# Reordered slots around the gated rounds and a second buffer for squares, in a six-layer local-attention and feed-forward kernel

### What is the reference?

```python
x = x + 0.5 * ffn_ref(layernorm(x))     # x is (4, 512, 128), float32
x = x + attn_ref(layernorm(x))          # softmax over a head axis of size 1
x = x + 0.5 * ffn_ref(layernorm(x))

def ffn_ref(x):                         # DEPTH 6, HEADS 16, DIM_HEAD 64, WINDOW 32
    for i in range(6):
        x = attn_layer(shift_tokens(x), Wqkv[i], q_scale[i], k_scale[i], Wo[i]) + x
        x = ffn_layer(shift_tokens(x), ln_g[i], ln_b[i], W1[i], b1[i], W2[i], b2[i]) + x
    return x

def attn_layer(x, Wqkv, qs, ksc, Wo):
    q, k, v = heads(x @ Wqkv)
    q, k = l2norm(q) * qs, l2norm(k) * ksc
    q, k = rotary(q, scale), rotary(k, 1 / scale)
    return local_attention(q, k, v) @ Wo    # 32 queries see 64 keys, scale 8, softmax

def ffn_layer(x, g, bln, W1, b1, W2, b2):   # 128 -> 2 x 341 -> 128
    hg = layernorm(x) * g + bln
    a, gate = split(hg @ W1 + b1)
    return a * gelu(gate) @ W2 + b2
```

### Which lines change?

Four things are changed. (1) In the gated projection the second and third of the three result buffers swap: step 1 now writes `tr1` and waits for the weights of attention (`pt_ready`), and step 2 writes `tr0` and waits for the addition of the attention output (`y_added`). The transposes of queries in the next slot then wait for the last gated step and not for the last but one. (2) In the slot after a gated one, ScalarE places the mask and copies the attention output out of PSUM before the exponentials; before, the copy came after exponentials, mask, squares and first guess. (3) VectorE adds the feed-forward result at the end of the slot of the down projection, after the sums of squares and ahead of the attention output's addition; before, it did so in the next slot. In that slot the sums of squares also move ahead of the attention output's addition. (4) The squares have two buffers, and ScalarE waits for the sums of one unit earlier.

```diff
--- before.py
+++ after.py
@@ -105,7 +105,7 @@
         xs = sb("xs", [P, SEQ])
         xs_hi = [sb(f"xs_hi{i}", [P, SEQ], F32R) for i in range(2)]
         xs_lo = [sb(f"xs_lo{i}", [P, SEQ], F32R) for i in range(2)]
-        sq = sb("sq", [P, 2 * UH, DH])
+        sq = [sb(f"sq{h}", [P, 2 * UH, DH]) for h in range(2)]
 
 
         rotated = sb("rotated", [P, 4, 2, UH, DH])
@@ -161,8 +161,8 @@
         o_ps = of_ps[:, :, 0:HS]
         f_ps = of_ps[:, :, HS:SEQ]
         wide = [tr0[:, :], tr1[:, :], s_ps[:, 0, :], s_ps[:, 1, :]]
-        gated_up = [f_ps[:, 0, :], tr0[:, 0:HS], tr1[:, 0:HS]]
-        gated_gate = [f_ps[:, 1, :], tr0[:, HS:SEQ], tr1[:, HS:SEQ]]
+        gated_up = [f_ps[:, 0, :], tr1[:, 0:HS], tr0[:, 0:HS]]
+        gated_gate = [f_ps[:, 1, :], tr1[:, HS:SEQ], tr0[:, HS:SEQ]]
 
         consts_in = sem("consts_in")
         consts_ready = sem("consts_ready")
@@ -527,8 +527,8 @@
             def squares(U):
 
                 act.wait_ge(qk_ready, ONE + U + 1)
-                act.wait_ge(summed, ONE + U)
-                nc.scalar.activation(sq[:, :, :].rearrange("p a d -> p (a d)"), qk_ps[:, :, :].rearrange("p a n -> p (a n)"),
+                act.wait_ge(summed, ONE + max(0, U - 1))
+                nc.scalar.activation(sq[U % 2][:, :, :].rearrange("p a d -> p (a d)"), qk_ps[:, :, :].rearrange("p a n -> p (a n)"),
                                      ACT.Square, scale=SQUARE_SCALE).then_inc(sq_ready, 1)
 
             def first_guess(U):
@@ -619,9 +619,13 @@
                     if live(p, n) and after_gated:
                         queries(n)
                         keys(n)
+                        if n > p * UPP:
+                            place_mask(n)
+                    if live(p, n - 2) and after_gated:
+                        outputs(n - 2)
                     if live(p, n - 1):
                         exps(n - 1)
-                    if live(p, n) and n > p * UPP:
+                    if live(p, n) and n > p * UPP and not after_gated:
                         place_mask(n)
                     if live(p, n + 2):
                         squares(n + 2)
@@ -630,7 +634,7 @@
                         keys(n)
                     if live(p, n + 1):
                         first_guess(n + 1)
-                    if live(p, n - 2):
+                    if live(p, n - 2) and not after_gated:
                         outputs(n - 2)
                     if live(p, n):
                         values(n)
@@ -721,7 +725,7 @@
                 h = U % 2
                 dve.wait_ge(sq_ready, ONE + U + 1)
                 dve.wait_ge(ss_ready, ONE + U)
-                nc.vector.tensor_reduce(ss_floor[:, :, 0], sq[:, :, :], AX_X, ALU.add).then_inc(summed, 1)
+                nc.vector.tensor_reduce(ss_floor[:, :, 0], sq[h][:, :, :], AX_X, ALU.add).then_inc(summed, 1)
                 dve.wait_ge(summed, ONE + U + 1)
                 dve.wait_ge(rn_ready, ONE + max(0, U - 1))
                 nc.vector.tensor_reduce(ss[h][:, :], ss_floor[:, :, :], AX_X, ALU.max).then_inc(ss_ready, 1)
@@ -803,18 +807,20 @@
                         spread(it)
                     if (it := ffn_of(p, n, NORM_AT + 1)) is not None:
                         normed_low(it)
-                    if (it := ffn_of(p, n, ADD_AT)) is not None:
-                        add_ffn(it)
                     if live(p, n + 2):
                         rotate(n + 2)
                     if live(p, n):
                         row_maxima(n)
                         differences(n)
+                    if (it := ffn_of(p, n, DOWN_AT)) is not None:
+                        if live(p, n + 2):
+                            square_sums(n + 2)
+                        add_ffn(it)
                     if live(p, n - 2):
                         add_output(n - 2)
                     if (it := ffn_of(p, n, GATED_AT)) is not None:
                         hidden(it)
-                    if live(p, n + 2):
+                    if live(p, n + 2) and ffn_of(p, n, DOWN_AT) is None:
                         square_sums(n + 2)
 
                 dve.wait_ge(xa_ready, ONE + SEQS * DEPTH * (p + 1))
@@ -893,7 +899,7 @@
                 else:
                     pe.wait_ge(vn_ready, ONE + U)
                 if (it := ffn_of(p, U - 1, GATED_AT)) is not None:
-                    pe.wait_ge(hid_ready, ONE + 2 * NCH * it + 5)
+                    pe.wait_ge(hid_ready, ONE + 2 * NCH * it + 6)
                 for a in range(PAIRS):
                     last = nc.tensor.transpose(tr0[:, a * P:(a + 1) * P],
                                                rot_c[h][:, 0, 2 * a:2 * a + 2, :].rearrange("p h d -> p (h d)"), ident[:, :])
@@ -1013,9 +1019,9 @@
                     c, m = CHUNKS[i // 2]
                     half = slice((i % 2) * HS, (i % 2 + 1) * HS)
                     if i == 1:
+                        pe.wait_ge(pt_ready, ONE + min(n, (p + 1) * UPP))
+                    if i == 2:
                         pe.wait_ge(y_added, ONE + min(n - 1, (p + 1) * UPP))
-                    if i == 2:
-                        pe.wait_ge(pt_ready, ONE + min(n, (p + 1) * UPP))
                     if i >= 3:
                         pe.wait_ge(hid_ready, ONE + 2 * NCH * it + i - 2)
                     for part in range(2):
```

### Where does the old version spend its time?

How to read it: one execution, slowest core, us unless ns; L and a number is a source line. 1 busy time by engine, 2 the same in 40 slices (tenths; PEclk the granted TensorE clock), 3 DMA queues, 4 the chain that set the end, 5 groups by cost and what they waited for, 6 DMA issues and landing times.

```text
span 3329.1 us, 150706 instructions
## 1 busy us (share of the span) xinstructions
PE 3079.3 (92%) x63810; PEld 2611.4 (78%) x63810; DVE 2689.4 (81%) x4403; ACT 2361.0 (71%) x4536; POOL 2594.5 (78%) x2894
## 2 busy tenths in 40 slices
PE   6999999999999999999779999999999999999997
PEld 4788888888878877877657888888788788788886
DVE  4888888888888878888558888888888888888884
ACT  4777777777777777777537777777777777777774
POOL 5987887888788878887349878878887888788773
PEclk8999999999999999999879999999999999999998
DMA  2222222221222222221102222222212212221211
GB/s 82 76 58 54 68 61 54 65 66 50 67 64 52 68 60 55 65 61 51 32 25 77 57 55 68 62 55 64 64 49 68 64 53 70 59 56 52 54 49 37
DMA packets 117860, 195.45 MB, mean 59 GB/s; under 512 B 23756, under 2 KB 36552, under 8 KB 117192
## 3 DMA queue, kind: packets, MB, share of 16 engines
q1 hardware_dynamic: 117192, 185.82, 20.9%
HBM read 33.71 MB, written 1.05 MB: 10 GB/s over the span
## 4 chain that ended last, share of the span: by engine, by line
PE 62%; POOL 13%; DVE 13%; ACT 6%; issue 6%; POOLq 0%; DMA 0%; DVEq 0%; ACTq 0%; SPq 0%
PE tr L985 8%; PE of_ps L970 7%; PE s_ps L933 5%; PE tr L946 5%; PE of_ps L1035 4%; POOL rotated L423 4%; PE qk_ps L871 4%; POOL rotated L452 3%; DVE ss_floor L724 3%; PE qk_ps L873 3%; PE qk_ps L872 3%; PE tr L898 3%; PE tr L871 3%; PE tr L911 2%; DVE fn_lo L772 2%
## 5 line engine op out<-in xcount | busy, mean ns | idle before, releaser
L423 POOL TENSOR_TENSOR rotated<-rotated 128x1024 f32<-128x1024 f32 x384 | 915.4, 2384 | 23.1 <-DVE rotated L717 23.1
L452 POOL TENSOR_TENSOR rotated<-rotated,rn 128x1024 f32<-128x1024 f32 x384 | 730.8, 1903 | 30.1
L429 POOL TENSOR_TENSOR prob<-prob,rden 128x512 f32<-128x512 f32 x384 | 437.8, 1140 | 391.5 <-DVE rden L749 391.5
L531 ACT ACTIVATE sq<-qk_ps 128x1024 f32<-128x1024 f32 x384 | 393.8, 1025 | 304.1 <-PE qk_ps L873 200.3
L711 DVE TENSOR_TENSOR rotated<-qk_ps,rot 128x1024 f32<-128x1024 f32 x384 | 469.0, 1221 | 140.4 <-ACT sq L531 125.9
L717 DVE TENSOR_TENSOR rotated<-qk_ps,rot 128x512 f32<-128x512 f32 x768 | 490.5, 680 | 0.0
L724 DVE TENSOR_REDUCE ss_floor<-sq 128x16 f32<-128x1024 f32 x384 | 464.0, 1208 | 0.4
L970 PE MATMUL of_ps<-pt,vs 64*64 64x32 f32 x12288 | 391.0, 222 | 68.2 <-DVE xa L788 65.1
L577 ACT ACTIVATE pt<-tr 128x512 f32<-128x512 f32 x384 | 230.0, 599 | 315.4 <-PE tr L946 315.2
L970 PEld LDWEIGHTS of_ps<-pt,vs 64*64 64x64 f32 x12288 | 325.7, 134 | 138.6 <-DVE xa L788 75.5
L985 PE MATMUL tr<-ot,wo 128*128 128x128 f32 x3072 | 408.9, 276 | 0.5 <-issue 0.5
(11 more groups left out here) (136 smaller groups left out, 7042.8 us busy)
## 6 DMA issues: line engine op xcount, KB each, us to landing
vs<-vn SPq DMA_DIRECT2D x384, 192.0 KB, 2.5
vs<-vtail SPq DMA_DIRECT2D x384, 64.0 KB, 2.0
vtail<-vn SPq DMA_DIRECT2D x384, 64.0 KB, 2.1
staging<-layer_wqkv_dram SPq DMA_DIRECT2D x72, 256.0 KB, 3.0
wo<-layer_wo_dram SPq DMA_DIRECT2D x12, 512.0 KB, 3.8
xs<-xa SPq DMA_DIRECT2D x48, 128.0 KB, 2.3
fs<-xa SPq DMA_DIRECT2D x48, 128.0 KB, 2.3
xs<-xa SPq DMA_DIRECT2D x48, 127.8 KB, 2.4
```

The costliest lines, as they stand in the source:

```text
L423: nc.gpsimd.tensor_tensor(rot_c[h], rot_c[h], rot_s[h], ALU.add).then_inc(rot_added, 1)
L429: nc.gpsimd.tensor_tensor(prob[h][:, :, :], prob[h][:, :, :], rden[h][:, :].unsqueeze(2).to_broadcast([P, 2 * PAIRS, KEYS]), ALU.mult).the ...
L452: nc.gpsimd.tensor_tensor(folded, folded, rn[:, :].unsqueeze(2).to_broadcast([P, 2 * UH, DH]), ALU.mult).then_inc(qkn_ready, 1)
```

### How long did it take before?

| what | value |
| --- | --- |
| profiled execution, its own time | 3330.9 us |
| its span in the trace | 3329.1 us |
| mean granted TensorE clock | 0.981 |
| TensorE busy | 3079.3 us, 92% |
| VectorE busy | 2689.4 us, 81% |
| GpSimd busy | 2594.5 us, 78% |
| ScalarE busy | 2361.0 us, 71% |
| chain that ended last | PE 62%, POOL 13%, DVE 13%, ACT 6%, issue 6% |
| add of the feed-forward result (xa L788), VectorE, x48 | 743 ns median |
| add of the attention output (xa L757), VectorE, in the round shown | 0.28 to 0.29 us |
| sums of squares, floor (ss L727), VectorE, in the round shown | 0.19 us |
| four transposes of queries, then of keys, TensorE | 0.44 us each in the chain |

### Faster or slower?

The edit saved 2.2% of the run time.

The kernel after the change took 3255.91 us (median of 4 runs, 3254.36 to 3258.25), the kernel before 3328.92 us on the same chip (4 runs, 3326.37 to 3331.45). The ratio is 0.9781, with a 95% interval of 0.9764 to 0.9798: 73 us, or 2.2%, faster. The profiled execution took 3254.36 us and its span is 3252.6 us.

A forecast was written before the change was run, and what follows sets the result against it. The prediction took TensorE, busy 92% of the span, as the bound: 121.7 us of waits less a new 67 us gives 55, plus 10 to 15 from ScalarE's wait, about 67 us in sum; forecast 3262 us, range 3234 to 3300.

The forecast's parts named there:

- The three waits before, less one new one, are the gain.: TensorE around the 48 gated rounds: waits of 21.5 + 35.1 + 65.1 = 121.7 us go, less 67 us new, leaving 55 us.
- The copy of the attention output comes earlier, so its 35.1 us go.: Before the down projection: ScalarE's copy, moved ahead of exponentials, squares and guess, ends before the scores do, saving 35.1 us.
- The new wait of the query transposes is 1.4 us a round, 67 us.: Query transposes wait for the attention output's addition, now behind sums of squares and feed-forward addition: 67 us over 48 rounds.
- The second buffer for the squares gives 10 to 15 us.: ScalarE's 103.5 us wait for the sums before squaring goes, mostly off the path; VectorE gets squares sooner, 10 to 15 us.
- The swap of the gated buffers saves nearly all of 21.5 us.: Gated step 1 starts at once; the attention output's addition is done about when step 2 needs it, saving nearly 21.5 us.

### Why the total was right and three of its steps were not

The forecast was 3262 us, in a range of 3234 to 3300 us, and the measured time is 3255.91 us. Its total was right, in part by luck; its account of where the gain comes from was wrong in part.

**The main cause.** VectorE's new order in the slot after a gated round makes the kernel faster: the feed-forward result is added before the sums of probabilities and the split of the tokens, and the sums of squares fill the time in which VectorE waited for the attention output (1.34 us in the round of the kernel before). TensorE had waited 65.1 us over 44 rounds for that addition before it could weigh values. With this part alone, the kernel took 3254.5 us against 3334.03 us, a ratio of 0.976; the whole change has 0.9781. With it alone undone, the ratio is 0.9979. The parts add up: about 78 us from this order, some 19 us from the swap of the gated buffers, nothing from the second buffer and 25 us lost by the earlier copy make 72 us, and 73 us were measured.

**"The three waits before, less one new one, are the gain."** As bookkeeping this closed: 121.7 us of waits became 45.1 us, and the span fell by 76.5 us (of which 4 us were busy time). As attribution it failed. The waits are in a row on two engines, and what one gives, the next can take.

**"The copy of the attention output comes earlier, so its 35.1 us go."** The wait went, but the gain did not come; this step was wrong. The copy moved ahead of the exponentials and squares that feed VectorE, and after the down projection TensorE needs VectorE's additions. With this part alone the kernel got slower, 3357.51 us against 3334.03 us. With it undone in the changed kernel the time was 3231.06 us, a ratio of 0.9694 against 0.9781, so it costs about 25 us of what the change could have brought. In the rounds read, VectorE's chain starts 0.53 us later with it. Without it the attention output's addition ends 0.34 us before the query transposes need it; with it, TensorE waits 1.02 us, and the transposes start 0.34 us later in all. This delay is 0.34 of the 0.60 us by which a round is longer; where the rest arises in the next slot is open.

**"The new wait of the query transposes is 1.4 us a round, 67 us."** The mechanism was right and the term too large: 43.7 us in 44 rounds, about 1.0 us in each, and the forecast counted 48 rounds. TensorE was ready when forecast, 8.67 us after the copy of the queries against 8.68, but this too was luck: the forecast let TensorE run 0.85 us ahead of the 9.37 us of before, which gives 8.52, and it ran 0.70 us ahead. The addition ended at 9.54 us and not at 10.1. The squares moved by 0.54 us and the differences by 0.53, not 0.8; and the durations were summed, while the trace shows VectorE's instructions starting before the one ahead has ended: from the start of the differences to the end of the addition it is 2.89 us, where their five durations add up to 3.11 us.

**"The second buffer for the squares gives 10 to 15 us."** It gives nothing that can be measured: 3258.47 us without it and 3255.91 us with it, in ratios 0.9775 and 0.9781, each known to about 0.002. ScalarE's 103.5 us of waiting was idle time ahead of a wait for projections, which grew by 57 us in its place. This term was a guess with no wait of TensorE behind it.

**"The swap of the gated buffers saves nearly all of 21.5 us."** Right: with the swap undone 21.3 us of waiting and 19 us of time came back (16 us by the ratios).

So the total was near because two errors partly cancel: the new wait was priced 23 us too high, and 12 us were credited to a buffer that brings none. And a sum of waits over the whole round hides that one of the parts loses time. With all terms as measured the forecast would have been about 3328 - 77 = 3251 us.

### What carries over to other kernels?

When two engines hand work to each other in turn, list the waits of a round in order, and for each one ask which engine's chain ends last once it is gone: a wait that is removed ahead of another wait is often only moved there. Before an instruction is moved forward, look at what it passes: here a copy that TensorE wanted 0.8 us earlier passed the exponentials and squares that set a wait two steps on. Parts of a bundled change are worth undoing one at a time, since a good total can hold a part that costs 25 us: the kernel without it, at a ratio of 0.9694, is the fastest of all that were run.

### What did the runs show of the hardware?

**A wait of TensorE can cost more than its length.** With ScalarE's reordering and not VectorE's, TensorE stood 2.52 us in the round shown. It then worked 1.4 us at a granted clock of 1.00, and in the 3.8 us behind that, at full busy share, the granted clock was 0.57 on average. Against the changed kernel busy time grew from 3075.3 to 3103.1 us, and the mean granted clock was 0.969 in place of 0.982. The trace's record of the clock has 39 stretches at the lower level there (209 us in all), against 12 (117 us) in the kernel with the whole change and 19 (127 us) in the kernel before. It did not follow every wait. Behind the waits for the feed-forward addition of 1.5 to 2.5 us it came in 25 of 42 rounds; in the kernel before, where they were 1.5 us, in 7 of 42; and behind the changed kernel's waits of about 1.0 us in none. The Trainium skill (TensorE: Matmul & The Clock Gate, What's actually happening) says that the throttled state is the default and that activity releases it. These traces agree, with two levels and the lower one more often behind longer waits.

**VectorE's split of the tokens took 0.64 us or up to 1.8 us, by what GpSimd was doing.** Its median was 0.64 us before, 1.06 us in the changed kernel, and 0.64 us again with ScalarE's reordering undone. Over 1 us were 3, 25 and 4 of the 48. The rows of the changed kernel:

```profile
1024.82 2.36 POOL L423 TENSOR_TENSOR rotated<-rotated 128x1024 f32<-128x1024 f32 x1
...
1026.67 1.07 DVE L700 TENSOR_TENSOR xs_lo<-xs,xs_hi 128x512 fp32r<-128x512 f32 x1
```

The split starts 0.51 us before GpSimd's addition ends at 1027.18 and ends 0.56 us after it, nearly its usual 0.64 us. The Trainium skill (SBUF — State Buffer, Who interferes with whom) says that a VectorE instruction with two SBUF inputs contends with a GpSimd instruction that reads SBUF, and that the shared port is an exclusive lock; both inputs are in SBUF here, and the trace agrees with a wait until GpSimd is done. Counted from the copy of the queries, GpSimd's addition starts at 8.44 us in this round and at 7.38 us in the rounds of the two kernels with the later copy; that the later exponentials shift it is argued from these starts. The overlap explains little of the 25 us. Of 42 rounds the split was slow in 21, and these are 0.60 us longer than the same rounds with ScalarE's reordering undone; the 21 in which it took its usual 0.64 us are 0.51 us longer all the same.
